# The last norm moved into a mixer's last output units, and six adapter units placed ahead of the router's gates, in a four-stage transformer kernel

## The edit

The norm of the last stage no longer has a phase of its own. In the last half of the mixer's last group, the slot behind an output unit normalises its tile and the slot behind that transposes and splits it, for tiles 0 to 5; tiles 6 and 7 follow in a new function that also computes the router. That last group is taken out of the loop on TensorE and GpSimd, as it was already on ScalarE and VectorE. The adapters stay in the mixer's block and use its tiles; their first six units go to six different banks, and the first half's order of units changes so that seven "g" units stand ahead of the first "o".

```diff
-            mixer_phase(nc, K, d, rows[3:5], bc_scratch, dt1, from_start, to_end)
-        with joined(nc, K):
-            gates = K.mem.enter_context(nc.sbuf_tensor("adapter_gates", [P, NT, NE], F32))
-            norm_phase(nc, K, "d", d["w_r1"], True)
-            router_phase(nc, K, d, 1, gates)
-            adapter_phase(nc, K, d, gates, out)
+            mixer_phase(nc, K, d, rows[3:5], bc_scratch, dt1, from_start, to_end, out)
...
+def tile_aggr(nc, K, dve, v, t):
+    dve.wait_ge(K.S[f"stats_{v}"], HEAD + t + 1)
+    nc.vector.bn_aggr(K.mv[:, t, :], K.st6[:, t, :]).then_inc(K.S[f"aggr_{v}"], 1)
+def tile_rstd(nc, K, pool, v, t, ve):
+    pool.wait_ge(K.S[f"aggr_{v}"], HEAD + t + 1)
+    alone(pool)
+    nc.gpsimd.tensor_scalar(ve[:, t:t + 1], K.mv[:, t, 1:2], EPS, None, ALU.add).then_inc(K.S[f"rs_{v}"], 1)
+    pool.wait_ge(K.S[f"rs_{v}"], HEAD + 2 * t + 1)
+    alone(pool)
+    nc.gpsimd.tensor_tensor(K.rstd[:, t:t + 1], ve[:, t:t + 1], K.mhalf[:, 0:1], ALU.pow).then_inc(K.S[f"rs_{v}"], 1)
+def tile_xn(nc, K, dve, v, t, xn):
+    dve.wait_ge(K.S[f"rs_{v}"], HEAD + 2 * t + 2)
+    dve.wait_ge(K.S[f"xnT_{v}"], HEAD + t - 3)
+    nc.vector.tensor_scalar(xn, K.X[:, t, :], K.mv[:, t, 0:1], K.rstd[:, t:t + 1],
+                            ALU.subtract, ALU.mult).then_inc(K.S[f"xn_{v}"], 1)
+def tile_xt_turn(nc, K, pe, v, t, xn, bank, lo_count):
+    pe.wait_ge(K.S[f"xn_{v}"], HEAD + t + 1)
+    pe.wait_ge(K.S[f"xl_{v}"], HEAD + lo_count)
+    for c in range(KC):
+        tr = nc.tensor.transpose(bank[:, c * P:(c + 1) * P], xn[:, c * P:(c + 1) * P], K.ident[:, :])
+    tr.then_inc(K.S[f"xnT_{v}"], 1)
+def tile_xt_hi(nc, K, act, v, t, bank):
+    act.wait_ge(K.S[f"xnT_{v}"], HEAD + t + 1)
+    nc.scalar.activation(K.XTH[:, :, t * P:(t + 1) * P], bank[:, :].rearrange("p (c n) -> p c n", c=KC),
+                         ACT.Copy).then_inc(K.S[f"xh_{v}"], 1)
+def tile_xt_lo(nc, K, dve, v, t, bank):
+    dve.wait_ge(K.S[f"xh_{v}"], HEAD + t + 1)
+    cols = slice(t * P, (t + 1) * P)
+    nc.vector.tensor_tensor(K.XTL[:, :, cols], bank[:, :].rearrange("p (c n) -> p c n", c=KC),
+                            K.XTH[:, :, cols].bitcast(F32), ALU.subtract).then_inc(K.S[f"xl_{v}"], 1)
...
+def adapter_router(nc, K, d, block, mem, gates, room, XN, XTB, XT_PREV, room_read, room_reads):
+    S = K.S
+    av, vv, tt, xs = (S[f"{n}_1"] for n in ("rt_a", "rt_v", "rt_T", "rt_x"))
+    N, U = K.slab, K.unit
+    def sb(name, shape, dt=F32):
+        return mem.enter_context(nc.sbuf_tensor(f"rt1_{name}", shape, dt))
+    scT = room[:, 0:2, :].rearrange("p t n -> p (t n)")
+    LG, E, R1, R2 = (room[:, 2 + i, :].rearrange("p (t e) -> p t e", t=NT) for i in range(4))
+    top, top2 = sb("top", [P, NT, 8]), sb("top2", [P, NT, 8])
+    se, rs, ws = sb("sum", [P, NT]), sb("rsum", [P, NT]), sb("wsum", [P, NT])
+    banks = [K.PT, K.PO]
+    last2 = (NT - 2, NT - 1)
...
+    @block.tensor
+    def _(pe):
+        for half in range(2):
+            t = last2[half]
+            tile_xt_turn(nc, K, pe, "d", t, XN[t % 4], XTB[t], XT_PREV[t])
+            if half == 0:
+                pe.wait_ge(S["mx_acc1"], HEAD + NT * G1 - 1)
+                pe.wait_ge(S["xl_d"], HEAD + NT // 2)
+            else:
+                pe.wait_ge(S["mx_acc1"], HEAD + NT * G1)
+                pe.wait_ge(S["xl_d"], HEAD + NT)
+            unit(nc, K, pe, half, channel_parts(K, N % 2, 0, half), wait_slab=N)
+        for i in range(2):
+            pe.wait_ge(av, HEAD + i + 1)
+            for t in range(4):
+                tr = nc.tensor.transpose(banks[i][:, t * P:(t + 1) * P], scT[:, (4 * i + t) * P:(4 * i + t + 1) * P], K.ident[:, :])
+            tr.then_inc(tt, 1)
...
+        def scores(half):
+            act.wait_ge(K.unit_done, HEAD + U + half + 1)
+            nc.scalar.activation(scT[:, half * HALF:(half + 1) * HALF], K.PJ[half][:, :], ACT.Copy).then_inc(av, 1)
+        tile_xt_hi(nc, K, act, "d", last2[0], XTB[last2[0]])
+        first_hi(nc, K, act, N + 1, U, SLAB)
+        act.wait_ge(room_read, HEAD + room_reads)
+        scores(0)
+        tile_xt_hi(nc, K, act, "d", last2[1], XTB[last2[1]])
+        scores(1)
...
+        tile_xt_lo(nc, K, dve, "d", last2[0], XTB[last2[0]])
+        split_lo(nc, K, dve, N + 1, (N + 1) % 2, 0)
+        tile_xn(nc, K, dve, "d", last2[1], XN[last2[1] % 4])
+        for c in range(1, KC):
+            split_lo(nc, K, dve, N + 1, (N + 1) % 2, c)
+        tile_xt_lo(nc, K, dve, "d", last2[1], XTB[last2[1]])
+        dve.wait_ge(av, HEAD + 4)
...
+    XT_PREV = [0, 1, 2, 0, 0, 3, 4, 5]
+        PX = mem.enter_context(nc.psum_tensor("mx_normed", [P, SLAB], F32))
+        XTB = [PX, PX, PX, PD[0], PD[1], PX, PD[0], PD[1]]
+        XN = [x[:, i * SLAB:(i + 1) * SLAB] for x in (BT, CT) for i in range(2)]
...
+                    if last and s == 1:
+                        for t in range(NT):
+                            if out_slot[t] + 2 == sl:
+                                tile_xt_turn(nc, K, pe, "d", t, XN[t % 4], XTB[t], XT_PREV[t])
...
-            with pe.Fori(0, G1) as g:
+            with pe.Fori(0, G1 - 1) as g:
                 for s in range(2):
-                    half(g, s)
+                    half(g, s, False)
+            for s in range(2):
+                half(G1 - 1, s, True)
...
+                    if last and s == 1:
+                        for t in range(NT):
+                            if out_slot[t] + 2 == sl:
+                                tile_xt_hi(nc, K, act, "d", t, XTB[t])
...
+                    if last and s == 1:
+                        for t in range(NT):
+                            if out_slot[t] + 2 == sl:
+                                tile_xt_lo(nc, K, dve, "d", t, XTB[t])
...
+                            tile_aggr(nc, K, dve, "d", i)
+                    if last and s == 1:
+                        for t in range(NT):
+                            if out_slot[t] + 1 == sl:
+                                if t == 0:
+                                    dve.wait_ge(S["mx_bt"], HEAD + G1)
+                                tile_xn(nc, K, dve, "d", t, XN[t % 4])
...
+                    if last and s == 1:
+                        for t in range(NT):
+                            if out_slot[t] + 1 == sl:
+                                tile_rstd(nc, K, pool, "d", t, ve)
...
-            with pool.Fori(0, G1) as g:
+            with pool.Fori(0, G1 - 1) as g:
                 for s in range(2):
-                    half(g, s)
-    K.slab += 6 * G1
-    K.unit += 2 * SLOTS * G1
-    K.tile += 2 * NT * G1
-
-
-def adapter_phase(nc, K, d, gates, out):
+                    half(g, s, False)
+            for s in range(2):
+                half(G1 - 1, s, True)
+            tile_rstd(nc, K, pool, "d", NT - 1, ve)
+        K.slab += 6 * G1
+        K.unit += 2 * SLOTS * G1
+        K.tile += 2 * NT * G1
+        gates = HS[:, 6, :].rearrange("p (t e) -> p t e", t=NT)
+        adapter_router(nc, K, d, block, mem, gates, HS, XN, XTB, XT_PREV, S["mx_hd"], 2 * NT * G1)
+        adapter_phase(nc, K, d, gates, out, block, GT, [K.PY, PX, PD[0], PD[1], K.PJ[0], K.PJ[1]])
+ORDER_AD = [[("g", 0), ("g", 1), ("g", 2), ("g", 3), ("g", 4), ("g", 5), ("g", 6), ("o", 0),
+             ("g", 7), ("o", 1), ("o", 2), ("o", 3), ("o", 4), ("o", 5), ("o", 6), ("o", 7)], GATE_OUT]
+TURN_AD = [[6, 7, 8, 10, 11, 12, 13, 14], TURN]
...
+    def bank(h, s):
+        return first_banks[s] if h == 0 and s < len(first_banks) else K.PJ[s % 2]
...
+                if h == 0 and s == 0:
+                    pe.wait_ge(S["mx_yb"], HEAD + 2 * NT * G1)
+                elif h == 1 and s < 2:
+                    pe.wait_ge(S["ad_gate"], HEAD + ORDER_AD[0][SLOTS + s - 2][1] + 1)
+                elif h == 0 and s < 8:
+                    if s >= 6:
+                        pe.wait_ge(K.y_ready, HEAD + m + order[s - 2][1] + 1)
+                elif order[s - 2][0] == "g":
+                    pe.wait_ge(K.y_ready, HEAD + m + order[s - 2][1] + 1)
                 else:
-                    pe.wait_ge(S["ad_gate"], HEAD + NT * h + pi + 1 - back)
+                    pe.wait_ge(S["ad_gate"], HEAD + NT * h + order[s - 2][1] + 1)
                 if kind == "g":
-                    unit(nc, K, pe, s % 2, token_parts(K, N % 2, i), wait_slab=n)
+                    unit(nc, K, pe, bank(h, s), token_parts(K, N % 2, i), wait_slab=n)
```

More of the change, by code:

```diff
@@ L915, in attention_phase, with router_phase @@
     K.tile += NT * KV0
-def router_phase(nc, K, d, layer, gates):
+def router_phase(nc, K, d):
     S = K.S
-    ld, av, vv, tt, xs = (S[f"{n}_{layer}"] for n in ("rt_ld", "rt_a", "rt_v", "rt_T", "rt_x"))
+    ld, av, vv, tt, xs = (S[f"{n}_0"] for n in ("rt_ld", "rt_a", "rt_v", "rt_T", "rt_x"))
     N, U = K.slab, K.unit
@@ L941, in _ @@
     def _(sp):
[L942 to L947, removed]
+        sp.dma_start(bias[:, :], d["router_bias"]).then_inc(ld, 16)
+        for i in range(2):
```

(164 more changed lines are left out.)

19 lines of the change are left out of this document (10 added, 9 removed).

## The program it belongs to

```python
def _L1_ffn_ref(x, A, B, Wr):
    K, TOPK, RANK = (64, 16, 16)
    SCALING = 32.0 / RANK
    xf = x.reshape(-1, x.shape[-1])
    scores = xf @ Wr.T
    top_vals, top_idx = jax.lax.top_k(scores, TOPK)
    gates = jax.nn.softmax(top_vals, axis=-1)
    G = jnp.zeros((N, K), xf.dtype).at[jnp.arange(N)[:, None], top_idx].set(gates)
    h = jnp.einsum('nd,krd->nkr', xf, A)
    out = jnp.einsum('nkr,kdr->nd', h * G[:, :, None], B)
    return (out * SCALING).reshape(*prefix, -1)
x = L0_attn_hidden_states
x = x + _L0_attn_ref(_layernorm(x, axis=-1), ...)
x = x + _L0_ffn_ref(_layernorm(x, axis=-1), ...)
x = x + _L1_attn_ref(_layernorm(x, axis=-1), ...)
x = x + _L1_ffn_ref(_layernorm(x, axis=-1), L1_ffn_A, L1_ffn_B, L1_ffn_Wr)
```

## The kernel as it stood

| | us |
|---|---|
| time, median of 3 (2746.18 to 2751.24) | 2746.46 |
| the profiled execution's own time | 2745.48 |
| its span | 2743.8 |
| TensorE matmul busy (PE) | 2571.3 (94%) |
| TensorE weight load busy (PEld) | 2043.1 (74%) |
| VectorE busy (DVE) | 1881.7 (69%) |
| GpSimd busy (POOL) | 1464.7 (53%) |
| ScalarE busy (ACT) | 1349.8 (49%) |

### Profiler output for the unedited kernel

One profiled execution on the slowest core, in us unless ns is written; L12 is line 12 of the kernel. 1 busy time (PEld: TensorE's weight loads), 2 busy tenths in 40 slices (PEclk: granted clock), 3 DMA queues, 4 the chain that ended last, 5 costly groups with the idle time before them and its releaser, 6 DMA issues. The chain is left out here.

```text
span 2743.8 us, 59270 instructions
## 1 busy us (share of the span) xinstructions
PE 2571.3 (94%) x19678; PEld 2043.1 (74%) x19678; DVE 1881.7 (69%) x2745; ACT 1349.8 (49%) x2481; POOL 1464.7 (53%) x1420
## 2 busy tenths in 40 slices
PE   4999999999999577899999999999999999999979
PEld 3778788787787455777777777777777777777767
DVE  5675665766666668667777677577677776785764
ACT  3433434434434344555664665565556646655621
POOL 1654655655556014456656566575566566665700
PEclk8999999999999789999999999999999999999999
DMA  2010010110110123211011101111111111111011
GB/s 89 24 51 30 29 47 23 39 43 23 43 39 8 30 85 119 72 33 50 33 45 50 38 33 50 41 37 54 33 50 33 41 53 38 33 49 41 10 51 46
DMA packets 72669, 119.10 MB, mean 43 GB/s; under 512 B 10311, under 2 KB 22215, under 8 KB 72374
## 3 DMA queue, kind: packets, MB, share of 16 engines
q1 hardware_dynamic: 72388, 115.61, 12.6%
HBM read 102.92 MB, written 12.65 MB: 42 GB/s over the span
## 5 line engine op out<-in xcount | busy, mean ns | idle before, releaser
L221 PE MATMUL proj<-slab_hi,XTL 128*128 128x512 f32 x832 | 362.0, 435 | 5.6 <-DVE ad_gate L1661 5.5
L204 DVE TENSOR_TENSOR slab_lo<-slab_raw,slab_hi 128x512 fp32r<-128x512 f32 (+2 forms) x272 | 255.1, 952 | 132.0 <-ACT slab_hi L195 105.4
L221 PE MATMUL proj<-XTH,slab_lo 128*128 128x512 f32 x736 | 298.7, 406 | 45.9 <-PEq L81 18.4
L223 PE MATMUL proj<-slab_hi,XTH 128*128 128x512 f32 x832 | 327.2, 393 | 0.0
L222 PE MATMUL proj<-slab_lo,XTH 128*128 128x512 f32 x832 | 325.5, 391 | 0.0
L223 PE MATMUL proj<-XTH,slab_hi 128*128 128x512 f32 x736 | 290.6, 395 | 0.0
L222 PE MATMUL proj<-XTL,slab_hi 128*128 128x512 f32 x736 | 290.5, 395 | 0.0
L1545 POOL TENSOR_TENSOR mx_gate<-mx_gate,mx_hd 128x512 f32<-128x512 f32 x128 | 172.1, 1344 | 126.6 <-DVE mx_hd L1470 115.5
L904 POOL TENSOR_TENSOR at_ropeA<-at_ropeA,at_ropeB 128x512 f32<-128x512 f32 x80 | 111.1, 1388 | 205.4 <-DVE at_ropeB L849 205.4
L221 PE MATMUL proj<-slab_hi,mx_otl 128*128 128x512 f32 x512 | 215.8, 421 | 0.0
L195 ACT ACTIVATE slab_hi<-slab_raw 128x512 fp32r<-128x512 f32 (+2 forms) x272 | 151.5, 577 | 121.8 <-PE proj L223 72.0
(11 more groups left out here) (312 smaller groups left out, 6747.8 us busy)
## 6 DMA issues: line engine op xcount, KB each, us to landing
slab_raw<-in_w_gate SPq DMA_DIRECT2D x64, 256.0 KB, 3.1
slab_raw<-in_w_out SPq DMA_DIRECT2D x64, 256.0 KB, 3.1
slab_raw<-in_w_x SPq DMA_DIRECT2D x60, 256.0 KB, 3.9
slab_raw<-in_w_q SPq DMA_DIRECT2D x32, 256.0 KB, 3.1
slab_raw<-in_w_g SPq DMA_DIRECT2D x32, 256.0 KB, 3.1
slab_raw<-in_w_o SPq DMA_DIRECT2D x32, 256.0 KB, 3.0
bc_scratch<-bc_acc SPq DMA_DIRECT2D x32, 256.0 KB, 2.0
slab_raw<-in_w_bc SPq DMA_DIRECT2D x20, 256.0 KB, 4.4
```

Source lines behind the costliest of these rows:

```text
L204: op = nc.vector.tensor_tensor(K.SL[par][:, c, 0:width], K.RAW[c][:, 0:width], hi, ALU.subtract)
L221: nc.tensor.matmul(to[:, 0:bh.shape[-1]], al, bh, start=(c == 0), stop=False)
L223: mm = nc.tensor.matmul(to[:, 0:bh.shape[-1]], ah, bh, start=False, stop=(c == KC - 1))
```

## Measured

The edit cost 0.59% of the run time.

The changed kernel takes 2763.86 us (median of 6, 2761.9 to 2767.33), before it 2746.89 us in the same sets: the ratio is 1.0059, with a 95% interval of 1.0048 to 1.0070. It is slower by 17 us where about 10 us faster were forecast. The profiled execution took 2765.94 us with a span of 2764.2 us, 20.4 us more than before.

The account below looks back on a forecast made before the run. TensorE was taken to bound nearly all of the span, except between mixer and adapters, where it waits for VectorE. Savings of 17 - 2.6 - 3.5 - 1 = about 10 us gave 2736.5 us, range 2731 to 2743.

Parts of the forecast that it names:

- the norm's chain shortened to one tile: Between last mixer unit and router: only tile 7 still has its chain, 7.6 us in place of 14.9, 7.3 saved.
- half of the router's units inside it: Behind the mixer: half of the router's 5.6 us runs inside the shortened 7.6 us gap, 2.8 us saved.
- no wait for the gates: At the adapters' start: six units, 17 us, cover the choice; the 5.55 us and most of 1.8 go, 7 us saved.
- 2.6 us of transposes: Inside the mixer: six transpose groups at 0.44 us each on the chain, 2.6 us given back.
- 3.5 us for a VectorE that would be a little too full: Mixer's last five slots: VectorE gets 1.1 us more per output tile and becomes the limit; with GpSimd's rstd, 3.5 us lost.
- 1 us of clock: 1 us given back to a lower clock in the shorter gap.
- The way to the other side: Eight output slots: VectorE sits out rstd's 2.27 us, holding up splits; 18 us go instead of 3.5, 2751 us; slower 0.04.

## Afterwards

### Why the prediction was wrong

**The main cause.** The change made the kernel 17 us slower because it put the transposition of each normalised tile into TensorE's program at a place where the tile is not ready by the order of the programs: VectorE normalises it only behind the next slot's gate or output work, and GpSimd makes its rstd only behind that slot's gate product and mean square. TensorE waited seven times, 28.9 us in all (4.15 to 5.30 us for tiles 0 to 3, 2.96 for tiles 4 to 6). With the normalising and the rstd moved ahead within their slots, and nothing else changed, the waits were 7.8 us and the kernel took 2736.1 us instead of 2763.9, against 2746.9 before the change.

**What was saved: right in its sum, with a little luck.** The prediction took 17 us out of the stretch behind the mixer: the norm's chain shortened to one tile, half of the router's units inside it, and no wait for the gates. From the last output unit to the end the kernel went from 128.7 to 111.7 us, 17.0 us. Two misses cancel in that: up to the adapters' first unit 9.2 us were saved (21.8 to 12.6) where 10.1 were forecast, as the time from the last output unit to the router's second half was put at 7.6 us and measured 8.5; from the adapters' first unit on, 7.9 us were saved (106.9 to 99.1) where 7 were forecast. The wait for the gates, 5.55 us before, is gone; with the old two banks put back, it returned with 5.58 us, that stretch took 120.0 us, and the kernel 2769.7 us, 5.9 us more by the medians.

**What was given back: the step that failed.** For the mixer's last half the prediction summed 2.6 us of transposes, 3.5 us for a VectorE that would be a little too full, and 1 us of clock: 7.1 us. Measured were 36.9 us (91.8 to 128.7). The stretch of the kernel with both orders moved splits it: TensorE is busy for 94.0 us there at a full clock, 3.4 us more than before the change, for the six groups of transposes (2.6 were forecast); the changed kernel is busy for 102.3 us at a granted clock of 0.89, so 8.3 us are the slower clock (1 was forecast); and 25.2 us are additional idle time, where 3.5 were forecast for a VectorE too full. So the step that failed is the 3.5 us, by its mechanism and not by its size alone, and the 1 us of clock with it. The error was to price the norm by how much work each slot holds. The engines had most of the time: moving two pieces of program within a slot, with the same work, took 27.7 us off the stretch. The question that was not asked is, for each tile on which TensorE waits, what stands ahead of its producer in the producer's own program, and when that can end. For tiles 4 to 6 the answer was in the diff: the producer stands behind work that needs the unit just issued, and TensorE's consumer stands in front of the next unit, so no overlap is possible, whatever the load.

**The way to the other side, as the prediction told it, was half seen.** As its strongest rival it let VectorE sit out the wait for rstd, 2.27 us in each of eight slots, and came to 2751 us. VectorE did wait for rstd, but only at tiles 0 to 3 (1.54, 2.62, 2.63 and 1.24 us, 8.0 in all), while TensorE's waits for these four were 20.0 us; and at tiles 4 to 6 VectorE had no such wait and TensorE still waited 2.96 us each. The 2.27 us itself was the wait for all eight tiles' rstd at once (a power of 128x8, 1.67 us); that of one tile took 0.57 us. With rstd alone moved ahead the kernel took 2749.3 us and tiles 0 to 2 still waited 1.87 us each; with normalising alone moved it took 2756.6 us and tiles 0 to 3 kept 4.1 to 5.3 us. Both had to go.

**The size left over.** Even with both moved, TensorE idles 7.0 us in the stretch, against 1.2 before the change. Some of it goes with rows that the prediction did not count: a normalising of 1.48 and 1.30 us instead of 0.55 at tiles 1 and 2, beside an addition on GpSimd, and a VectorE that waits 0.98 us for the rstd of tile 4. From 2614.5 to 2620 us VectorE has no idle row, so a part may also be the full VectorE that the prediction feared; the parts were not separated, and how much of it a further order could take back was not tried.

**The unrolled last group** on TensorE and GpSimd is not the cause of the slowdown: the kernel with both orders moved has it as well and is 10.7 us faster than before the change. A small cost of it is not excluded.

### What to carry to other kernels

When work moves from a phase of its own into another engine's slots, write down for one slot what each engine has in its program, in order, and follow each wait of the bottleneck engine back: the producer must stand, in its own program, ahead of everything that needs the bottleneck's newest unit. A sum of busy times per slot says whether the work fits; only the order says whether it overlaps. Here the same operations added 37 us or 9 us to one stretch by their place within a slot.

### What the runs showed of the hardware

Part of the price of a wait is paid behind it. In the changed kernel, after the waits of 4.15 to 5.30 us, the four transposes took 1.12 us instead of 0.66, and matmuls came 0.43 us apart instead of 0.23, which is the lower of the clock's two levels (1.2 against 2.4 GHz); the granted clock was 0.76 from 2580 to 2620 us. After its waits of 2.96 us the matmuls ran at the upper level, but in the kernel with rstd alone moved one wait of 2.96 us, following a wait of 3.96, again came out with transposes of 1.11 us. So 25.2 us of additional idle time in the stretch brought 8.3 us of slower matmuls with it.

An instruction of VectorE can take twice as long beside one of GpSimd. Normalising one 128x512 tile took 0.53 to 0.55 us at tiles 3 to 7 of the changed kernel, but 1.20 to 1.26 us at tiles 0 to 2, each time with a 128x512 product of 1.04 us on GpSimd that had started 0.07 to 0.12 us before it. With the rstd alone moved ahead, the normalising started first at tiles 1 and 2 (by 0.15 and 0.13 us) and took 0.54 us, and it was GpSimd's product beside it that took longer, 1.51 and 1.53 us where others of its kind took 1.26 to 1.29. So about 0.7 us of each of the changed kernel's first three waits goes with this overlap and not with the order on VectorE alone; no run here was made to test it.
